# Order of the expert layer changed: routed experts behind the shared gate and up products, shared down products in the last stage

## What was changed

The turned blocks of x1 stay in SBUF, one tile for each block, and the gate and up products read them there. x1 is stored twice by rows, to `x1_rows` and to `total`. The hidden values of the shared expert stay in SBUF for all four blocks. The down products of the shared expert leave the block loop and stand behind the last routed expert, in `finish_tensor`; VectorE adds each tile of them to the tile of `total` loaded from DRAM, and the norm and the store follow tile by tile. One hidden product is put into the routing chain of VectorE. Two loops of ScalarE (the attention units, the mix blocks) are written out. The SBUF allocation is regrouped to make room.

```diff
-    x1T_blocks = nc.dram_tensor("x1T_blocks", (NBLK, P, HC * BLK), F32).ap()
...
-            by_units(act, emit)
+            for u in range(UNITS):
+                emit(u, u % 3, u // 3)
...
-            with act.Fori(0, NB) as b:
+            for b in range(NB):
...
-                    act.dma_start(x1_rows[bass.ds(blk * BLK, BLK), :].rearrange("(t p) h -> p t h", p=P),
-                                  x1_out[k][:]).then_inc(x1_stored[k], 16)
-                    act.wait_ge(x1T_kept, BT * blk + BT + 2)
-                    act.dma_start(x1T_blocks[bass.ds(blk, 1), :, :].rearrange("a p n -> (a p) n"),
-                                  x1T[k][:].rearrange("p c n -> p (c n)")).then_inc(x1T_stored[k], 16)
+                    for rows in (x1_rows, total):
+                        act.dma_start(rows[blk * BLK:(blk + 1) * BLK, :].rearrange("(t p) h -> p t h", p=P),
+                                      x1_out[k][:]).then_inc(x1_stored[k], 16)
...
+            shared_hidden(dve, 0, 1)
             dve.wait_ge(counts_done, 1)
...
             for blk in range(NBLK):
-                for f in range(0 if blk == 0 else 1, NSF):
-                    gate_up(blk, f)
-                if blk + 1 < NBLK:
-                    gate_up(blk + 1, 0)
-                pe.wait_ge(s_hidden, NSF * blk + NSF + 2)
-                for t in range(BT):
-                    pe.wait_ge(s_added, BT * blk + t + BT - 1)
-                    for f, (f0, fn) in enumerate(SFT):
-                        last = nc.tensor.matmul(bank(4 + t % 2), s_hid[0:fn, f, t * P:(t + 1) * P], wsd[0:fn, f, :],
-                                                start=(f == 0), stop=(f == NSF - 1))
-                    last.then_inc(s_down, 1)
+                for f, (f0, fn) in enumerate(SFT):
+                    step = NSF * blk + f
+                    pe.wait_ge(s_hidden, step + 1)
+                    for dst, off, done in ((bank(f % 2), 0, s_gate), (bank(2 + f % 2), SI, s_up)):
+                        for c in range(HC):
+                            last = nc.tensor.matmul(dst[0:fn, :], wsgu[:, c, off + f0:off + f0 + fn], x1T[blk][:, c, :],
+                                                    start=(c == 0), stop=(c == HC - 1))
+                        last.then_inc(done, 1)
+                    if step == 1:
+                        route_tensor(pe)
...
-                for t in range(BT):
-                    dve.wait_ge(s_down, BT * blk + t + BT + 1)
-                    nc.vector.tensor_tensor(s_sum[k][:, t, :], bank(4 + t % 2), sx_rows[:, t, :], ALU.add).then_inc(s_added, 1)
...
+        DOWN_BANKS = (7, 0, 1, 2, 3, 4, 5, 6)
+
+        def finish_tensor(pe):
+            for t in range(TT):
+                blk, tok = t // BT, slice(t % BT * P, t % BT * P + P)
+                if t == 6:
+                    pe.wait_ge(e_scaled, E)
+                if t >= 8:
+                    pe.wait_ge(f_pre, t - 7)
+                for f, (f0, fn) in enumerate(SFT):
+                    last = nc.tensor.matmul(bank(DOWN_BANKS[t % 8]), s_hid[blk][0:fn, f, tok], wsd[0:fn, f, :],
+                                            start=(f == 0), stop=(f == NSF - 1))
+                last.then_inc(s_down, 1)
...
         def finish_sync(sp):
             sp.wait_ge(scattered, 16 * E)
...
+            sp.wait_ge(e_down, E)
+            for n in range(TT // FP):
+                sp.dma_start(f_in[n][:], total[n * FP * P:(n + 1) * FP * P, :].rearrange("(t p) h -> p t h", p=P))\
+                  .then_inc(f_loaded[n], 16)
...
         def finish_vector(dve):
...
+            dve.wait_ge(scattered, 16 * E)
+            for t in range(TT):
+                k = t % 2
+                row = f_in[t // FP][:, t % FP, :]
+                dve.wait_ge(f_loaded[t // FP], 16)
+                dve.wait_ge(s_down, t + 1)
+                nc.vector.tensor_tensor(row, bank(DOWN_BANKS[t % 8]), row, ALU.add).then_inc(f_pre, 1)
+                dve.wait_ge(f_pre, t + 1)
+                nc.vector.bn_stats(stats2[k][:], row).then_inc(f_stats, 1)
+                dve.wait_ge(f_stats, t + 1)
+                settle(dve)
+                nc.vector.bn_aggr(mv2[k][:], stats2[k][:]).then_inc(f_mv, 1)
+                dve.wait_ge(f_std, t + 1)
+                nc.vector.reciprocal(std2[k][:, 1:2], std2[k][:, 0:1]).then_inc(f_inv, 1)
+                dve.wait_ge(f_inv, t + 1)
+                if t >= FR:
+                    dve.wait_ge(f_stored[t % FR], 16 * (t // FR))
+                nc.vector.tensor_scalar(f_out[t % FR][:], row, mv2[k][:, 0:1], std2[k][:, 1:2],
+                                        ALU.subtract, ALU.mult).then_inc(f_done, 1)
 
         def finish_scalar(act):
...
+            act.wait_ge(scattered, 16 * E)
+            for t in range(TT):
+                k = t % 2
+                act.wait_ge(f_mv, t + 1)
+                nc.scalar.activation(std2[k][:, 0:1], mv2[k][:, 1:2], ACT.Sqrt, bias=eps_col[:], scale=1.0).then_inc(f_std, 1)
+                act.wait_ge(f_done, t + 1)
+                act.dma_start(of[t * P:(t + 1) * P, :], f_out[t % FR][:]).then_inc(f_stored[t % FR], 16)
...
             experts_tensor(pe)
+            finish_tensor(pe)
```

More of the change, by code:

```diff
@@ L93, in build @@
         ident = sb("ident", [P, P], F32)
-        Wo_sb = sb("Wo_sb", [P, HC, H], F32)
-        bo_bc = sb("bo_bc", [P, H], F32)
         gwT = sb("gwT", [P, HC, E], F32)
-        wsgu = sb("wsgu", [P, HC, 2 * SI], F32)
         wsd = sb("wsd", [P, NSF, H], F32)
@@ L100, in build @@
         den_c = [sb(f"den_c{b}", [P, NH * SEQ // P], F32) for b in range(NB)]
[L101 to L107, removed]
-        spare_row = sb("spare_row", [C, 1], F32)
-        zero_part = sb("zero_part", [C, H // 8], F32)
+        spare_row = sb("spare_row", [C, 1], F32)
+        table = sb("table", [C, E, 6], F32)
+        slot_w = sb("slot_w", [C, E], F32)
+        slot_src = sb("slot_src", [C, E], F32)
+        slot_src_i = sb("slot_src_i", [C, E], I32)
+        slot_dst_i = sb("slot_dst_i", [C, E], I32)
+        src_i = [sb(f"src_i{k}", [C, 1], I32) for k in range(GR)]
+        dst_i = [sb(f"dst_i{k}", [C, 1], I32) for k in range(GR)]
+        w_col = [sb(f"w_col{k}", [C, 1], F32) for k in range(GR)]
+        low = ExitStack()
+        Wo_sb = sb("Wo_sb", [P, HC, H], F32, low)
+        bo_bc = sb("bo_bc", [P, H], F32, low)
+        wsgu = sb("wsgu", [P, HC, 2 * SI], F32, low)
+        seg8 = sb("seg8", [P, TT, G], F32, low)
+        seg16 = sb("seg16", [P, E, TT], F32, low)
+        seg32 = sb("seg32", [P, TT, E], F32, low)
+        before = sb("before", [P, P], BF16, low)
+        all_ones = sb("all_ones", [P, P], BF16, low)
+        iota_c = sb("iota_c", [P, TT, C], BF16, low)
+        facts = sb("facts", [P, TT, E, 6], BF16, low)
+        zero_part = sb("zero_part", [C, H // 8], F32, low)
         st1 = ExitStack()
@@ L159, in build @@
         pick = sb("pick", [P, E], BF16, st2)
[L160 to L167, removed]
         st3 = ExitStack()
@@ L174, in build @@
         x1_out = [sb(f"x1_out{k}", [P, BT, H], F32, st3) for k in range(2)]
-        x1T = [sb(f"x1T{k}", [P, HC, BLK], F32, st3) for k in range(2)]
+        x1T = [sb(f"x1T{blk}", [P, HC, BLK], F32, st3) for blk in range(NBLK)]
         logitT = [sb(f"logitT{k}", [P, P], F32, st3) for k in range(2)]
@@ L181, in build @@
         st3.close()
+        st4 = ExitStack()
+        wgu = [sb("wgu0", [P, HC, 2 * I], F32, st4)]
+        wd = [sb("wd0", [P, len(FT), H], F32, st4)]
+        wgu += [sb("wgu1", [P, HC, 2 * I], F32, st4)]
+        wd += [sb("wd1", [P, len(FT), H], F32, st4)]
+        xg = [sb(f"xg{k}", [C, H], F32, st4) for k in range(GR)]
+        sb("x1T_rest", [P, 25 * P], F32, st4)
+        s_hid = [sb(f"s_hid{blk}", [P, NSF, BLK], F32, st4) for blk in range(NBLK)]
+        s_sig = [sb(f"s_sig{k}", [P, BLK], F32, st4) for k in range(2)]
+        st4.close()
+        st2.close()
+        low.close()
         st6 = ExitStack()
-        wgu = [sb(f"wgu{k}", [P, HC, 2 * I], F32, st6) for k in range(2)]
-        wd = [sb(f"wd{k}", [P, len(FT), H], F32, st6) for k in range(2)]
-        xg = [sb(f"xg{k}", [C, H], F32, st6) for k in range(GR)]
+        wgu += [sb(f"wgu{k}", [P, HC, 2 * I], F32, st6) for k in range(2, GR)]
+        wd += [sb(f"wd{k}", [P, len(FT), H], F32, st6) for k in range(2, GR)]
         xgT = [sb(f"xgT{k}", [P, HC, C], F32, st6) for k in range(2)]
@@ L190, in build @@
         e_out = [sb(f"e_out{k}", [C, H], F32, st6) for k in range(2)]
[L193 to L204, removed]
-        st5 = ExitStack()
[L207 to L213, removed]
+        st6.close()
+        st5 = ExitStack()
+        f_in = [sb(f"f_in{n}", [P, FP, H], F32, st5) for n in range(TT // FP)]
+        f_out = [sb(f"f_out{k}", [P, H], F32, st5) for k in range(FR)]
+        stats2 = [sb(f"stats2_{k}", [P, 6], F32, st5) for k in range(2)]
+        mv2 = [sb(f"mv2_{k}", [P, 2], F32, st5) for k in range(2)]
+        std2 = [sb(f"std2_{k}", [P, 2], F32, st5) for k in range(2)]
```

(153 more changed lines are left out.)

## What the kernel has to compute

```python
x = _layernorm(x + attention(x))          # x1: 2048 x 512, all f32
# routed experts: E = 32, C = 96 rows each, H = 512, I = 352
xb = buf[:E * C].reshape(E, C, h)                     # rows gathered by expert
g, u = jnp.split(jnp.einsum('ech,ehf->ecf', xb, w_gate_up), 2, axis=-1)
yb = jnp.einsum('eci,eih->ech', _silu(g) * u, w_down)
out = weighted sum of each row's experts
# shared expert: inner width 704
gs, us = jnp.split(x @ ws_gate_up, 2, axis=-1)
out = out + _silu(gs) * us @ ws_down
x = _layernorm(x + out)
```

## The kernel as it stood

| | |
|---|---|
| median of 3 runs | 1490.91 us (1490.23 to 1491.71) |
| profiled execution, its own time | 1486.81 us |
| its span | 1485.0 us |
| PE (TensorE matmul) busy | 1389.4 us, 94% of the span |
| DVE (VectorE) busy | 852.6 us, 57% |
| ACT (ScalarE) busy | 658.1 us, 44% |
| POOL (GpSimd) busy | 212.8 us, 14% |
| mean granted TensorE clock | 0.972 |

### Profiler output for the unedited kernel

One profiled execution on the slowest core, in us unless ns is written; L12 is line 12 of the kernel. 1 busy time (PEld: TensorE's weight loads), 2 busy tenths in 40 slices (PEclk: granted clock), 3 DMA queues, 4 the chain that ended last, 5 costly groups with the idle time before them and its releaser, 6 DMA issues.

```text
span 1485.0 us, 33739 instructions
## 1 busy us (share of the span) xinstructions
PE 1389.4 (94%) x13433; PEld 686.3 (46%) x13433; DVE 852.6 (57%) x985; ACT 658.1 (44%) x1293; POOL 212.8 (14%) x381
## 2 busy tenths in 40 slices
PE   7898999999999999999999979899999999999990
PEld 4444444434434443444443334334444378877870
DVE  3377888878888888888886236725242111111114
ACT  2224777767777777777777522101000011011112
POOL 1102400000000000000003241000000113333320
PEclk9999999999999999999999998999999999999995
DMA  5436201111101111101132275302101079999957
GB/s 183 120 91 209 50 22 33 43 39 41 43 12 42 43 44 37 43 25 28 47 100 69 66 264 192 129 2 84 67 18 57 22 274 344 337 330 336 324 143 234
DMA packets 92022, 170.28 MB, mean 115 GB/s; under 512 B 10464, under 2 KB 32096, under 8 KB 90864
## 3 DMA queue, kind: packets, MB, share of 16 engines
q1 hardware_dynamic: 79216, 138.84, 29.5%
q0 software_dynamic: 5696, 12.78, 3.9%
q10 hardware_dynamic: 6976, 16.78, 2.9%
HBM read 128.19 MB, written 39.78 MB: 113 GB/s over the span
## 4 chain that ended last, share of the span: by engine, by line
PE 81%; issue 6%; DVE 4%; ACT 3%; DMA 3%; POOL 1%; SPq 1%; ACTq 0%; POOLq 0%; DVEq 0%
PE pair L761 14%; PE pair L778 13%; PE pair L714 13%; PE pair L1499 11%; PE pair L1239 10%; PE pair L1259 6%; PE pair L1509 5%; PE pair L458 4%; ACT probs L860 2%; PE pair L939 2%; PE pair L439 1%; DVE rowmax L836 1%; DMA f_in<-total 1%; ACT o_sb L850 1%; PE pair L1488 1%
## 5 line engine op out<-in xcount | busy, mean ns | idle before, releaser
L836 DVE TENSOR_REDUCE rowmax<-pair 128x1 f32<-128x1024 f32 x512 | 603.4, 1218 | 92.4 <-PE pair L714 76.1
L860 ACT ACTIVATE probs<-pair 128x512 f32<-128x512 f32 x1024 | 536.1, 602 | 171.9 <-PE pair L778 167.5
L778 PE MATMUL pair<-Qa,Ka 99*32 99x512 bf16 x4096 | 408.4, 382 | 10.6 <-ACT probs L860 8.6
L714 PE MATMUL pair<-Ka,Qa 96*32 96x512 bf16 x3904 | 393.4, 382 | 0.0
L761 PE MATMUL pair<-probs,V_unit 128*32 128x512 f32 x2048 | 267.9, 597 | 6.0 <-ACT probs L860 2.4
L778 PEld LDWEIGHTS pair<-Qa,Ka 99*32 99x32 bf16 x4096 | 116.6, 97 | 173.8 <-ACT probs L860 90.8
L714 PEld LDWEIGHTS pair<-Ka,Qa 96*32 96x32 bf16 x3904 | 111.0, 97 | 176.5 <-DVE rowmax L836 81.8
L1239 PE MATMUL pair<-sx,wsgu 128*128 128x512 f32 (+1 forms) x384 | 175.2, 612 | 4.3 <-DVE s_hid L1331 4.1
L1499 PEld LDWEIGHTS pair<-xgT,wgu 128*128 128x128 f32 (+1 forms) x1536 | 162.7, 183 | 16.8 <-issue 15.3
L1499 PE MATMUL pair<-xgT,wgu 128*128 128x96 f32 (+1 forms) x1536 | 162.4, 265 | 1.2 <-ACT xgT L1533 1.2
L1239 PEld LDWEIGHTS pair<-sx,wsgu 128*128 128x128 f32 (+1 forms) x384 | 69.9, 186 | 100.1 <-issue 95.0
(11 more groups left out here) (151 smaller groups left out, 891.8 us busy)
## 6 DMA issues: line engine op xcount, KB each, us to landing
wgu<-in_L_ffn_w_gate_up SPq DMA_DIRECT2D x32, 1408.0 KB, 10.5
wd<-in_L_ffn_w_down SPq DMA_DIRECT2D x32, 512.0 KB, 5.2
o_raw<-o_sb SPq DMA_DIRECT2D x32, 256.0 KB, 2.1
q_parts<-qk_split SPq DMA_DIRECT2D x48, 128.0 KB
Qa<-q_parts SPq DMA_DIRECT2D x32, 192.0 KB
wd<-in_L_ffn_w_down SPq DMA_DIRECT2D x32, 192.0 KB, 7.3
x_in<-in_L_attn_hidden_state SPq DMA_DIRECT2D x4, 1024.0 KB, 6.9
Qa<-q_parts SPq DMA_DIRECT2D x32, 128.0 KB
```

The source lines that it names most:

```text
L714: mm = nc.tensor.matmul(pair[n % 2][c:c + 32, half * 512:(half + 1) * 512], Qa[buf][0:KR, qb, h, qt * P + c:qt * P + c + 32], Ka[buf][0:KR ...
L778: mm = nc.tensor.matmul(bank(4 + (buf + n) % 3)[c:c + 32, :], Ka[buf][0:KM, kt * P + c:kt * P + c + 32], Qa[buf][0:KM, qb, h, :], start=Tr ...
L836: nc.vector.tensor_reduce(rowmax[qb][:, n:n + 1], tile[:], AX.X, ALU.max).then_inc(s_reduced, 1)
L860: nc.scalar.activation(probs[s % 2][:, h, :], bank(4 + (buf + n) % 3), ACT.Exp).then_inc(exp_done, 1)
```

## Measured

New time over old: 0.9625, so faster.

The changed kernel takes 1434.72 us (median of 4 runs, 1432.9 to 1436.86) against 1490.57 us (1489.93 to 1491.71): a ratio of 0.9625, 95% interval 0.9608 to 0.9642, or 55.9 us less.

A forecast was written before the change was run, and what follows sets the result against it. TensorE was taken as the limit from the shared expert to the last routed expert, then idle. Gains of 35.3 us at the end and 4.1 us of wait sum to 39.4 us: 1490.9 to 1451.5 us, range 1444 to 1460 us.

The forecast's parts named there:

- The end: After the last routed expert: the moved down products leave 6.2 us exposed instead of 41.5, a gain of 35.3 us.
- The wait in the routing chain: At the gate and up products: placing one hidden product earlier should remove TensorE's wait of 4.1 us.
- No new wait for the first gather: Before the first expert: gather issued at 1160.3 us, landing in 6.2 us, 7.2 at most; no new wait expected.
- the stored and reloaded turned x1 hidden already: At the shared expert's gate and up products: storing and reloading turned x1 was already hidden; no gain counted.
- ScalarE's written-out attention loop: In attention: strongest way to a slower time; stalling 2.8 us in each of 16 units (45 us) gives about 1496 us.

## Looking back

### Why the time came out below the range

The main cause of the measured outcome is that the shared down products, 88.5 us of TensorE, now run behind the last routed expert, where before nothing was left to do for TensorE. The time from the last expert's output to the end, less those products, fell from 38.9 to 5.5 us: 33.4 of the 49.9 us between the two spans. With the down products held back until `total` had been loaded, the kernel took 1458.3 us instead of 1434.7, as TensorE stood still for 22.2 us. In the traces that run gives back 23.9 of the 33.4 us: they come from the products running while the scatters land and `total` is loaded. The other 9.5 us stay with the products held back, where the norm and store of a tile still go on beside the products of later tiles; that this is their cause was not tested by itself.

This cause was forecast. The time came out below the range because of what the forecast left out or sized too small: the attention loop, the clock behind a wait, and a difference between executions.

Step by step:

- **The end: right, 2 us too large.** 35.3 us were forecast for the end (41.5 us down to 6.2), 33.4 measured. The forecast began its 41.5 us at an expert's output (e_out) at 1443.52 us that is the last but one; the last is at 1446.10 us, and TensorE worked until then. The exposed chain of the last tile lasted 3.0 us (2.8 forecast), its store 2.5 us (at most 3.4 forecast).
- **The wait in the routing chain: right, but too small.** The forecast was that with one hidden product of the shared expert placed earlier in VectorE's routing chain, a wait of TensorE of 4.1 us for it goes away. It did. The wait also lowered TensorE's clock behind it: with the hidden product put back behind the routing chain the wait was 4.46 us, the 48 products behind it ran at a granted clock of 0.92 and took 22.7 us instead of 20.8, and the kernel took 1440.7 us, 6.0 us more. The forecast counted only the idle time.
- **No new wait for the first gather, and the stored and reloaded turned x1 hidden already: right.** The first gather was issued 10.6 us before its use, and the gathers landed in at most 8.0 us; the expert stage takes 252.1 us in both kernels. Among TensorE's waits before, none is for the turned x1 loaded back.
- **ScalarE's written-out attention loop: the step that failed.** The forecast put it in the sum with nothing, and named it only as the strongest way to a slower time, 2.8 us in each unit. It worked the other way. The loop that it replaced was the cost: at each of its three back edges (the jumps from the end of the loop body to its start) ScalarE fell behind, TensorE lost about 2.8 us of busy time, and after two of them the clock fell (0.96 and 0.97 over 40 and 50 us). Without the loop the last exp of attention came 11.7 us earlier, and attention from its first to its last exp was 10.5 us shorter. The kernel before with this loop alone written out took 1476.5 us, a ratio of 0.9911 (0.9891 to 0.9931); the changed kernel with the loop put back took 1444.4 us, 9.7 us more, which lies within the stated range, but only by 0.4 us. The trace before had the sign of it: TensorE's scores products waited 8.6 us for probs (the exp results), in only 8 waits of up to 1.6 us, too few and too long for the even pace of 1024 exp. Asking where in time those waits stood would have put six of them, 8.1 us, at the loop's edges.

Together: the gain was 16.5 us larger than forecast (55.9 against 39.4). In the traces 8.4 us of that lie ahead of the first gate and up product, where the forecast had nothing, and 3.9 us between it and the first expert (8.0 against 4.1); the end gave 1.9 us less. About 6 us more lie between the traces and the timed runs. That the end was sized too large hides part of the two others, which is luck.

What exactly holds ScalarE at a back edge is not shown in full. Of its gaps there the profile puts two to "issue", where it sees nothing that ScalarE waited for (1.66 us at the first edge, 1.61 us at the third); in the changed kernel with the loop put back it puts all of them to TensorE's products, which themselves wait for ScalarE. The Trainium skill, "Runtime: NRT & Kernel Launch", section "Instruction fetch mechanics", says that a taken branch to a target outside the two instruction pages at hand makes the engine fetch the page before it goes on. The trace agrees as far as it goes: in the 20 to 22 us around each edge an instruction queue (q14) moved 3 packets, also with the loop put back into the changed kernel; in 22 us of the written-out loop, at the same point of the attention, 1. Which engine's instructions q14 brings is not shown. No run here changed the length of the loop body, so another cost of the loop's turn is not ruled out.

Of the 55.9 us between the medians, 49.9 us are seen in the traces. The other 6.0 us lie between the profiled executions and the timed ones: before, the profiled one was 3.8 us below its median, after, 2.1 us above. One such difference is in the mix stage, where TensorE's wait for the numerators that GpSimd scales was 9.2 us in the changed kernel's trace, and 6.0 to 7.8 us in those of the three variants of it. Why executions of the kernel before differ by 4 us stays open. ScalarE's other loop, that of the mix stage, was not put back by itself. No gain shows there: from the last exp to the first gate and up product it is 81.9 us before, 82.6 us before with the attention loop alone written out, and 81.6 to 85.2 us in the changed kernel and its three variants.

### What to carry to other kernels

Look for products that need nothing of the last stage and whose result only the end needs. Here, moved to the end, they covered the landing, the loading and the norm of what came before, 33.4 us, and their own last tile left a short chain of 3.0 us and a store of 2.5 us. Count a wait of TensorE with the clock behind it, not with its idle time alone. When an engine other than the limiting one runs in a loop, look where in time the few long waits for it lie: if their distance is one turn of the loop, try the loop written out.

### What the runs showed of the hardware

A loop on ScalarE whose turn covers three attention units (134 us) cost 2.0 to 2.9 us of TensorE's busy time at each of its three back edges (in the kernel before it was busy for 36.83 of 40 us around the first, and for 39.70 us where the loop was written out), and writing it out gained 9.7 us in one kernel and 13.3 us (interval 10.3 to 16.2) in the other. A stop of TensorE of 4.46 us was followed by 22.6 us at a mean granted clock of 0.92, one of 22.2 us (granted clock 0.61 in it) by 20.8 us at 0.93 (means over products at 1.2 GHz first, with 0.60 over the first 3.6 us and 0.51 over the first 3.1 us, and at 2.4 GHz then): in these two runs a stop of five times the length cost no more by the clock behind it.
